# A GRU and a quantized feed-forward block: sums copied by another engine, x products begun during the load, arctanh by Newton steps

**Profiler page.** How to read it: one execution, slowest core, us unless ns; L and a number is a source line. 1 busy time by engine, 2 the same in 40 slices (tenths; PEclk the granted TensorE clock), 3 DMA queues, 4 the chain that set the end, 5 groups by cost and what they waited for, 6 DMA issues and landing times.

```text
span 303.4 us, 6660 instructions; the slowest of 8 cores (299.7 to 303.4 us)
## 1 busy us (share of the span) xinstructions
PE 194.8 (64%) x2546; PEld 84.1 (28%) x2546; DVE 204.8 (68%) x579; ACT 137.5 (45%) x325; POOL 102.1 (34%) x210
## 2 busy tenths in 40 slices
PE   2129379998999555565565555645728535788592
PEld 0004124343443222232232222221213111334241
DVE  0207866878556888866678888755647886488971
ACT  1000142354341555655535556555384645286930
POOL 1200202324222333345554444333313632257500
PEclk9999959999999999999999999997585995799988
DMA  4999991000000134320001453300000000000001
GB/s 88 326 326 342 343 278 59 2 2 3 1 2 2 23 136 157 131 114 2 4 0 63 137 163 129 141 0 0 2 0 1 3 1 0 2 0 0 0 25 53
DMA packets 6580, 23.23 MB, mean 77 GB/s; under 512 B 512, under 2 KB 904, under 8 KB 5392
## 3 DMA queue, kind: packets, MB, share of 16 engines
q1 hardware_dynamic: 6544, 22.76, 22.7%
HBM read 22.24 MB, written 0.52 MB: 75 GB/s over the span
## 4 chain that ended last, share of the span: by engine, by line
DVE 38%; PE 29%; ACT 16%; DMA 5%; issue 5%; POOL 3%; SPq 2%; DVEq 1%; POOLq 0%; ACTq 0%
PE bank L482 13%; PE bank L460 10%; ACT opened L657 6%; DVE inner L812 5%; DMA stage<-w_ih 5%; DVE inner L815 5%; DVE keep_new L819 5%; DVE share_new L824 4%; DVE change_hi L843 4%; DVE change_flat L839 4%; PE bank L547 3%; DVE whh_lo L886 2%; DVE gates L803 2%; ACT inner L659 2%; PE bank L475 2%
## 5 line engine op out<-in xcount | busy, mean ns | idle before, releaser
L482 PE MATMUL bank<-whh_hi,change_hi 128*32 128x384 f16 x848 | 47.8, 349 | 68.2 <-DVE change_hi L843 68.2
L327 POOL TENSOR_TENSOR share_old<-opened,hcur 128x128 f32<-128x128 f32 x52 | 25.7, 494 | 91.7 <-ACT opened L657 91.7
L460 PE MATMUL bank<-stage 128*32 128x384 f32 x512 | 49.3, 519 | 11.0 <-DMA stage<-w_ih 11.0
L657 ACT ACTIVATE opened<-bank,sc 128x256 f32<-128x256 f32 x53 | 25.1, 473 | 62.1 <-PE bank L482 62.1
L482 PEld LDWEIGHTS bank<-whh_hi,change_hi 128*32 128x32 f16 x848 | 19.2, 100 | 102.7 <-DVE change_hi L843 92.8
L475 PE MATMUL bank<-gates,by_c 128*32 128x384 f32 x424 | 47.7, 529 | 0.0
L342 POOL TENSOR_TENSOR hcur<-share_new,share_old 128x128 f32<-128x128 f32 x56 | 30.2, 539 | 47.7 <-DVE share_new L824 47.7
L659 ACT ACTIVATE inner<-inner 128x128 f32<-128x128 f32 x56 | 17.3, 309 | 46.6 <-DVE inner L815 46.6
L812 DVE SCALAR_TENSOR_TENSOR inner<-bank,sc,opened 128x128 f32<-128x128 f32 x53 | 18.5, 349 | 28.6 <-ACT opened L657 28.5
L754 ACT ACTIVATE raw<-raw,at 128x512 f32<-128x512 f32 x48 | 31.6, 706 | 0.0
L745 ACT ACTIVATE scr<-raw 128x512 f32<-128x512 f32 x48 | 29.4, 613 | 0.0
(11 more groups left out here) (145 smaller groups left out, 241.8 us busy)
## 6 DMA issues: line engine op xcount, KB each, us to landing
raw<-w SPq DMA_DIRECT2D x12, 1024.0 KB, 5.4
stage<-w_ih SPq DMA_DIRECT2D x4, 768.0 KB, 12.9
stage<-w_hh SPq DMA_DIRECT2D x3, 768.0 KB, 18.6
stage<-x_t SPq DMA_DIRECT2D x1, 1024.0 KB, 8.0
gains<-g SPq DMA_DIRECT2D x1, 1024.0 KB, 25.3
stage<-w_hh SPq DMA_DIRECT2D x2, 384.0 KB, 20.8
gains<-g SPq DMA_DIRECT2D x2, 256.0 KB, 25.4
stage<-x_res SPq DMA_DIRECT2D x1, 512.0 KB, 6.5
```

The costliest lines, as they stand in the source:

```text
L460: last = pe.matmul(x_bank[i % 2][tile(j), P:], xT[:, k, tile(place(i))], wih[:, k, j, :], start=(k == 0), stop=(k == KC - 1), skip_group_c ...
L482: last = pe.matmul(sum_bank[t % RING][tile(j), 0:G3], state[:, tile(k)], w[:, k, j, :], start=False, stop=False, skip_group_check=True)
L657: act.activation(opened[:, :], sums[:, P:G3], ACT.Sigmoid, scale=scale).then_inc(opened_done, 1)
```

**Starting point.**

| what | value |
|---|---|
| time, median of 3 | 304.98 us (304.88 to 304.99) |
| profiled execution: its own time / span of the slowest core | 305.24 us / 303.4 us |
| granted TensorE clock of the eight cores, mean | 0.922 to 0.939 |
| busy share of PE, DVE, ACT, POOL | 64%, 68%, 45%, 34% |
| chain that ended last: DVE, PE, ACT, DMA | 38%, 29%, 16%, 5% |
| keep_new, VectorE, 56 times | 467 ns each |
| share_new, VectorE, 56 times | 295 ns each |
| copy of the sums (keep_gates), VectorE, 32 times | 582 ns each |
| first change_hi (step 3) starts / first product ends | 44.0 us / 46.9 us |
| interval between two change_hi, steps 4 to 15, mean | 4.56 us (49.50 to 99.68 us) |
| the same, steps 16 to 22 | 3.59 us |
| the same, steps 25 to 37 | 3.69 us |
| the same, steps 45 to 47, where a product takes 1.50 us for 0.86 | 4.32 us |
| the same, 47 to 48, over the logarithm | 7.20 us (219.67 to 226.87 us) |

**Reference program.**

```python
def cell(h, x):                       # GRU, scanned over 512 time steps, D = 512
    i_r, i_z, i_n = jnp.split(x @ W_ih + b_ih, 3, axis=-1)
    h_r, h_z, h_n = jnp.split(h @ W_hh + b_hh, 3, axis=-1)
    r = jax.nn.sigmoid(i_r + h_r)
    z = jax.nn.sigmoid(i_z + h_z)
    n = jnp.tanh(i_n + r * h_n)
    return (1.0 - z) * n + z * h

def _rmsnorm(x, g):
    return g * (x * jax.lax.rsqrt(jnp.mean(x * x, axis=-1, keepdims=True) + EPS))
def _act_quant(x):                    # value of the straight-through form
    scale = 127.0 / jnp.clip(jnp.max(jnp.abs(x), axis=-1, keepdims=True), 0.0001, None)
    return jnp.clip(jnp.round(x * scale), -128, 127) / scale
def _ternary_quant(w):
    s = jnp.mean(jnp.abs(w))
    return jnp.round(jnp.tanh(w / (s + EPS))) * jnp.arctanh(s)
def _linear_bit(x, w, g):
    return jnp.einsum('bsd,od->bso', _act_quant(_rmsnorm(x, g)), _ternary_quant(w))

y = scan(cell, cond_2048, x)          # x is 4 x 512 x 512, hidden size H = 2048
h = jax.nn.silu(_linear_bit(y, w1, g1)) * _linear_bit(y, w2, g2)
out = x + _linear_bit(h, w3, g3)
```

**Change tried.**

- The five small loads are issued by ScalarE; SyncE begins with x and W_ih.
- The first five blocks of x products run together, each W_ih row block as it lands, in seven banks (x_home); eight blocks stand ahead of the recurrence, and the halves of the other eight are spread over steps 3 to 13.
- The bound on W_hh that sets its float16 scale is a sum of absolute values by ScalarE with accum_out in place of maxima by VectorE; the scale factor goes from 2^12 to 2^14. VectorE makes more of whh_hi, ScalarE less.
- keep_new is 1 - z by constants, and H_SCALE enters in share_new, which becomes a scalar_tensor_tensor.
- The kept sums are copied by ScalarE.
- arctanh of the three means: a rational first value and three Newton steps, tanh on ScalarE and the arithmetic on GpSimd, in steps 46 to 49; the logarithm is gone.
- A Silu of one element stands behind the last step.

```diff
...
     RING = 3
-    AHEAD = 5
+    AHEAD = 8
+    TOGETHER = 5
     G3 = 3 * P
...
-        X_JOBS = [(BLIND + i // 2, i % 2) for i in range(2 * (STEPS - AHEAD))]
+        X_JOBS = [(3, 0), (4, 0), (5, 0), (6, 0), (6, 1), (7, 0), (8, 0), (8, 1), (9, 0), (10, 0), (10, 1), (11, 0), (12, 0),
+                  (12, 1), (13, 0), (13, 1)]
         X_MATMULS = KC * KC
+        def x_home(i):
+            first = (x_bank[0], x_bank[1], h_bank[0], h_bank[1], sum_bank[2], sum_bank[0], sum_bank[1])
+            return first[i] if i < len(first) else x_bank[i % 2]
+        def x_before(i):
+            return i - 1 if i > TOGETHER + 3 else (i % 2 + 1 if i > TOGETHER + 1 else 0)
...
             if (t, late_part) in X_JOBS:
-                return AHEAD + X_JOBS.index((t, late_part)) // 2
+                n = X_JOBS.index((t, late_part))
+                return AHEAD + n // 2, n % 2
             return None
+        def x_ready(t):
+            return [AHEAD + n // 2 for n in range(1, len(X_JOBS), 2) if X_JOBS[n][0] == t]
...
         LOG = MEAN[-1] + 1
+        NEWTON = 3
...
         def _(sp):
-            sp.dma_start(h0[:, :], h0_t).then_inc(small_in, 16)
-            sp.dma_start(identf[:, :], ident).then_inc(small_in, 16)
-            sp.dma_start(b_in, b_rows).then_inc(small_in, 16)
-            sp.dma_start(b_to_in, b_to).then_inc(small_in, 16)
-            sp.dma_start(carry_h[:, :], carry).then_inc(small_in, 16)
             sp.dma_start(xT[:, :, :], x_t.rearrange("(k p) n -> p k n", p=P)).then_inc(x_in, 16)
...
         def _(pool):
-            for i, value in enumerate((1.0 / D, 1.0 / H, EPS, -0.5, 0.0, ROUND, 1.0)):
+            for i, value in enumerate((1.0 / D, 1.0 / H, EPS, -0.5, 0.0, ROUND, 1.0, -1.0)):
                 last = pool.memset(kconst[:, i:i + 1], value)
...
+            chained = [0]
+            def chain(ins):
+                chained[0] += 1
+                ins.then_inc(root_chain, 1)
+                pool.wait_ge(root_chain, chained[0])
+            def first_root():
+                pool.wait_ge(mean_sb, 3)
+                chain(pool.tensor_tensor(at[:, 5, :], at[:, 0, :], at[:, 0, :], ALU.mult))
+                chain(pool.tensor_scalar(at[:, 6, :], at[:, 5, :], -9.0, 15.0, ALU.mult, ALU.add))
+                chain(pool.tensor_tensor(at[:, 7, :], at[:, 6, :], kconst[:, 7:8].broadcast_to([P, 3]), ALU.pow))
+                chain(pool.tensor_scalar(at[:, 8, :], at[:, 5, :], -4.0, 15.0, ALU.mult, ALU.add))
+                chain(pool.tensor_tensor(at[:, 9, :], at[:, 8, :], at[:, 0, :], ALU.mult))
+                pool.tensor_tensor(at[:, 3, :], at[:, 9, :], at[:, 7, :], ALU.mult).then_inc(root_done, 1)
+            def next_root(n):
+                pool.wait_ge(root_tanh, n)
+                chain(pool.tensor_tensor(at[:, 5, :], at[:, 4, :], at[:, 4, :], ALU.mult))
+                chain(pool.tensor_scalar(at[:, 6, :], at[:, 5, :], -1.0, 1.0, ALU.mult, ALU.add))
+                chain(pool.tensor_tensor(at[:, 7, :], at[:, 6, :], kconst[:, 7:8].broadcast_to([P, 3]), ALU.pow))
+                chain(pool.tensor_tensor(at[:, 8, :], at[:, 0, :], at[:, 4, :], ALU.subtract))
+                chain(pool.tensor_tensor(at[:, 9, :], at[:, 8, :], at[:, 7, :], ALU.mult))
+                pool.wait_ge(root_done, n)
+                pool.tensor_tensor(at[:, 11 if n == NEWTON else 3, :], at[:, 3, :], at[:, 9, :], ALU.add)\
+                    .then_inc(root_done, 1)
...
                     keep_base(t + 1)
+                if t == LOG:
+                    first_root()
+                if LOG < t <= LOG + NEWTON:
+                    next_root(t - LOG)
                 if t == GAINS:
...
         def _(pe):
-            pe.wait_ge(const_done, 2)
-            def to_row(of, col, made, n):
+            def to_row(of, made, n):
...
+            def everywhere(col, n):
...
+            def x_matmul(i, k, j):
+                return pe.matmul(x_home(i)[tile(j), P:], xT[:, k, tile(place(i))], wih[:, k, j, :], start=(k == 0),
+                                 stop=(k == KC - 1), skip_group_check=True)
...
                 if part != 1:
-                    at_least(pe, x_sb, i - 1)
+                    at_least(pe, x_sb, x_before(i))
                 half = X_MATMULS // 2
...
                 for m in these:
-                    k, j = m // KC, m % KC
-                    last = pe.matmul(x_bank[i % 2][tile(j), P:], xT[:, k, tile(place(i))], wih[:, k, j, :],
-                                     start=(k == 0), stop=(k == KC - 1), skip_group_check=True)
+                    last = x_matmul(i, m // KC, m % KC)
                 if part != 0:
...
                     if t < STEPS:
-                        pe.wait_ge(x_sb, t + 1)
+                        pe.wait_ge(x_sb, t + 3 if t < BLIND + 2 else t + 1)
                     at_least(pe, gates_kept, c.stored(min(t - RING, LAST - 1)))
...
                 pe.wait_ge(S.xq_done, 2 * j + 2)
+                if S is ffn and j == 0:
+                    pe.wait_ge(const_done, 2)
                 xqT_bank = bank[XQ_BANK[j]][:, :].bitcast(BF16)
...
-            pe.wait_ge(small_in, 80)
-            pe.matmul(shift_bank[:, :], b_to_in, b_in, start=True, stop=True, skip_group_check=True).then_inc(bias_ps, 1)
-            pe.wait_ge(bias_sb, 1)
-            to_row(rowm[:, KC + 1:KC + 2], P, max_done, 1)
+            pe.wait_ge(const_done, 1)
             pe.wait_ge(x_in, 16)
-            for i in range(AHEAD):
-                if i == 0:
-                    for k in range(KC):
-                        pe.wait_ge(wih_in[k], 16)
-                if i == AHEAD - 1:
-                    pe.wait_ge(hscale_sb, 1)
-                    to_row(rowm[:, KC:KC + 1], P + 1, max_done, 2)
+            for k in range(KC):
+                pe.wait_ge(wih_in[k], 16)
+                for i in range(TOGETHER):
+                    for j in range(KC):
+                        last = x_matmul(i, k, j)
+                    if k == KC - 1:
+                        last.then_inc(x_ps, 1)
+                    if k == 1 and i == 1:
+                        pe.wait_ge(bias_sb, 1)
+                        to_row(rowm[:, KC + 1:KC + 2], max_done, 1)
+                    if k == 1 and i == TOGETHER - 1:
+                        everywhere(P, 1)
+                if k == 0:
+                    pe.wait_ge(small_in, 80)
+                    pe.matmul(shift_bank[:, :], b_to_in, b_in, start=True, stop=True, skip_group_check=True)\
+                        .then_inc(bias_ps, 1)
+            x_matmuls(TOGETHER, None)
+            x_matmuls(TOGETHER + 1, 0)
+            to_row(rowm[:, KC:KC + 1], max_done, 2)
+            x_matmuls(TOGETHER + 1, 1)
+            everywhere(P + 1, 2)
+            for i in range(TOGETHER + 2, AHEAD):
                 x_matmuls(i, None)
...
                 if t == BLIND:
-                    pe.wait_ge(whh_hi_done, KC)
+                    pe.wait_ge(whh_hi_done, KC + 1)
                 if mode != "blind":
...
                     products(t - 1, change_hi[:, (t - 1) % RING, :], whh_lo).then_inc(rest_ps, 1)
-                if (i := x_part(t, 0)) is not None:
-                    x_matmuls(i, 0)
+                if (job := x_part(t, 0)) is not None:
+                    x_matmuls(*job)
                 if t + 1 < MAIN:
...
                     shift(t + 1)
-                if (i := x_part(t, 1)) is not None:
-                    x_matmuls(i, 1)
+                if (job := x_part(t, 1)) is not None:
+                    x_matmuls(*job)
                 if t == TOKENS:
...
+            def keep_gates(t):
+                act.wait_ge(rest_ps, main_count.stored(t))
+                act.activation(gates[:, place(t), 0:G3], sum_bank[t % RING][:, 0:G3], ACT.Identity, scale=INV_C)\
+                    .then_inc(gates_kept, 1)
...
+            act.dma_start(h0[:, :], h0_t).then_inc(small_in, 16)
+            act.dma_start(identf[:, :], ident).then_inc(small_in, 16)
+            act.dma_start(b_in, b_rows).then_inc(small_in, 16)
+            act.dma_start(b_to_in, b_to).then_inc(small_in, 16)
+            act.dma_start(carry_h[:, :], carry).then_inc(small_in, 16)
             act.wait_ge(const_done, 1)
...
             act.wait_ge(table_set, 1)
+            def total_weight(n):
+                k, j = min(n, KC - 1), slice(0, KC) if n < KC - 1 else slice(KC // 2 * (n - KC + 1), KC // 2 * (n - KC + 2))
+                act.wait_ge(whh_in[n], 16)
+                act.activation(whh_hi[:, k, j, :], whh_raw[:, k, j, :], ACT.Abs,
+                               accum_out=rowm[:, n:n + 1] if n < KC else rowm[:, KC + 2:KC + 3]).then_inc(total_done, 1)
             for t in range(MAIN):
+                if t == 0:
+                    total_weight(0)
+                    total_weight(1)
+                if t == 1:
+                    total_weight(2)
+                if t == 2:
+                    total_weight(3)
+                    total_weight(4)
                 if t == BLIND:
```

(96 more changed lines are left out.)

**After the run.** The kernel now needs 2.8% less time.

| | before | changed |
|---|---|---|
| time, median of 8 runs | 304.88 us (304.29 to 304.99) | 296.28 us (295.63 to 297.05) |
| ratio, 95% interval | 1 | 0.972 (0.9706 to 0.9735) |
| profiled execution: its time / span of the slowest core | 305.24 / 303.4 us | 296.43 / 294.6 us |
| PE, DVE, ACT, POOL busy, us | 194.8, 204.8, 137.5, 102.1 | 196.2, 174.1, 154.2, 109.3 |
| granted TensorE clock of the cores | 0.922 to 0.939 | 0.915 to 0.937 |

The kernel became 8.6 us faster. Times are medians of fast runs; beside the first four experiments the kernel before took 305.28 us, and beside the last two it ran in the chip's slower state (316.9 us), so those two are set against the changed kernel's 296.28 us. Where the time went is read from the step marks: the start of each change_hi (the transposed input of the next step), on each of the eight cores.

What follows compares the result with a forecast made beforehand. A chain of 56 dependent steps, then the feed-forward part, was taken to bound the kernel, overlapped only by preparation. Sum: 305.0 - 6.3 - 4.5 - 2.9 + 1.3 + 0.6 = 293.2 us, range 289.2 to 297.5.

Steps and rivals of the forecast that it cites:

- The start: Up to the first real product: it ends at 40 to 41 us instead of 46.9, -6.3 us.
- The five issues of 0.4 us on SyncE's queue: Start: five small loads leave SP's queue, about 0.4 us each in the chain of waits, 2.1 us in all.
- Steps 4 to 14: Forecast as steps 3 to 14: fewer, spread half blocks and less DVE work, 4.56 us to about 4.1, -4.5 us.
- The arctanh: Step 46: three table loads of 1.28 us leave the chain, only tanh remains, -2.9 us.
- Its cost on GpSimd: GpSimd runs a chain of some 2.3 us in four steps, with about 1.5 us free: +1.3 us.
- keep_new and share_new: Recurrence steps: keep_new may shorten in later steps, share_new may lengthen by 0.03 to 0.06 us; near zero.
- The copies on ScalarE: They fit ACT's idle time except in steps 21 and 37, which hold both kinds of weight work: +0.6 us.
- The silu table: It was loaded while DVE still made scales, so the change gains nothing.
- The slow case: share_new 0.06 us more in 56 steps, sigmoids 0.3 later in 32, GpSimd 1 a step, load unmoved: about 306.

Runs made afterwards that it cites:

- the first four experiments: Each put back into the changed kernel: copies on VectorE 293.42 us; old keep_new and share_new 295.75; old x-product order 300.58; W_hh maxima on VectorE 301.29.
- the last two: Each put back into the changed kernel: arctanh by the logarithm, 298.16 us; the five small loads at the head of SyncE's queue, 297.99 us.

**Why the prediction was right, and where its sum was wrong.**

It forecast 293.2 us within 289.2 to 297.5 and a faster kernel; 296.28 us was measured for 304.88, 8.6 us less where 11.8 were forecast.

The main cause of the gain is that the recurrence starts 6.35 us earlier and then finds TensorE free. With one part of the change at a time put back into the changed kernel (296.28 us), VectorE's maxima of W_hh cost 5.0 us (301.29), the old order of the x products 4.3 (300.58), the logarithm with its table loads 1.9 (298.16), and the small loads ahead of the large ones 1.7 (297.99). Against them, the copies of the kept sums on ScalarE cost 2.9 us (293.42 with them on VectorE) and the new forms of keep_new and share_new 0.5 at the most (295.75, with runs that overlap). The sum, 12.9 - 3.4 = 9.5 us, is near the 8.6 measured; the parts overlap a little.

"Step t" below runs from the start of change_hi, the transposed input, of step t to that of the next, as a median of the eight cores.

- The start, -6.3 us, with the first product with W_hh ending at 40 to 41 us: measured -6.35 to the input of step 4, and 40.81 us for 47.08. The five issues of 0.4 us on SyncE's queue, said to be worth 2.1 us, are worth 1.7 in the time and 2.07 at the start. The forecast read 1.67 us of maximum in each of the three steps without W_hh; the third holds two of 0.87, 5.1 us in all. It also counted on running the first x blocks during the load, and that isn't shown to help the start: with the old order of x products, five blocks ahead in place of eight, step 4 begins 0.6 us earlier still. And it had no term for TensorE's clock. Before, and again with the maxima put back, every core was granted 0.50 from between 33 and 39 us to between 41 and 47 us; a block of x products in the way of the first product ran at 0.56 and took 4.83 us before, half a block at 0.50 took 2.77 with the maxima put back. In the changed kernel the clock stays at 1.00 there, so part of the start's gain is the clock's; how much, no run separates.
- Steps 4 to 14, -4.5 us: measured -4.49 (3.67 in steps 4 to 13 and 0.82 in step 14). The reason was right for the larger part, TensorE's queue: with only the x products put back, TensorE is busy 32.2 us of 35 again and steps 4 to 13 take 3.9 us more, though VectorE stays relieved. The relief of VectorE gave only the 0.82 us of step 14. The forecast's own figures, 4.56 us a step down to 4.1 over eleven steps, give 5.1 and not 4.5; a step measured 4.15.
- The arctanh, -2.9 us for three table loads of 1.28: measured -2.83. Its cost on GpSimd, +1.3, was oversized: 0.1 to 0.4 us in the steps that hold the chains. The first chain itself was judged right (2.3 us, measured 2.5); what isn't shown is why it costs so little, and the likely reason is that steps of 4.3 us leave GpSimd more room than the 1.5 us taken from steps of 3.6. The forecast didn't say how 1.3 follows from 2.3, 1.5 and four steps.
- keep_new and share_new, near zero: about right. share_new takes 0.06 us more in every step. keep_new no longer ends behind the tanh from step 24 on, and those steps take 3.65 us for 3.69, the longer share_new included.
- The copies on ScalarE, +0.6 us, is the term that failed: putting them back gave 2.9 us. The collisions were named rightly, the two steps in which ScalarE holds sums of |w| of one weight and tanhs of another, but they cost 0.46 us each and not 0.3. And each core pays once more, in one of the two: the longer step leaves TensorE idle for 2.20 us where other steps leave 1.52, its granted clock falls to 0.50 for 3.4 us, and the products take 1.46 us for 0.83, another 0.5 to 0.9 us. The forecast took a delay on ScalarE as worth its own length, no more. A further 1.6 us of the 2.9 come back from step 40 on, where only one copy is left; they belong to the next point.
- Not in the sum at all: from step 40 on the changed kernel loses about 2.9 us (0.73 in steps 40 to 46, 0.78 in steps 48 to 54 and 1.36 behind them). Two steps there, 43 and 54, are 0.36 us long by themselves (last section). Most of the rest goes with the clock. In these steps it changes between its two levels several times, first falling in step 44 or 45 before and in step 42 to 44 now, and cores of one and the same execution differ by it. Steps 40 to 46 on three cores of the changed kernel, and last on a core of the kernel with the copies on VectorE (stretch, length, busy time of PE, PEld, DVE, ACT, POOL, granted clock, DMA share, GB/s):

```profile
...
184.18:210.84 26.66, 15.30 (x192) 5.91 (x192) 13.82 (x53) 13.78 (x44) 10.02 (x21) 0.87 0.06 24
...
184.91:212.13 27.22, 16.84 (x192) 6.26 (x192) 13.81 (x54) 13.60 (x42) 10.05 (x21) 0.81 0.02 6
...
184.82:212.69 27.87, 17.53 (x192) 6.53 (x192) 13.83 (x54) 13.62 (x43) 10.04 (x21) 0.76 0.03 11
...
185.59:211.18 25.59, 13.00 (x192) 5.49 (x192) 14.84 (x55) 13.04 (x41) 10.12 (x21) 1.00 0.02 7
...
```

  The same work takes 26.66, 27.22 and 27.87 us as the mean granted clock is 0.87, 0.81 and 0.76, and 25.59 at 1.00 without the long step. Before, six cores took 26.5 us at 0.88 and two 27.1 at 0.81. The tail goes the same way: before, 42.9 to 43.3 us on six cores and 44.5 on the two with more of the lower clock; now 43.8 to 45.2. At the start of the feed-forward part the changed kernel's slowest core has

```profile
...
255.50:259.00 3.50, 3.50 (x11) 1.22 (x9) 2.06 (x3) 2.10 (x4) 2.43 (x4) 0.55 0.00 0
...
```

  and the kernel before, on a core whose tail is about of median length (43.1 us),

```profile
...
264.00:267.00 3.00, 3.00 (x15) 1.27 (x13) 1.93 (x3) 2.94 (x5) 2.20 (x4) 1.00 0.00 0
...
```

  The token transposes took 1.11 us for 0.66, and the first products of the feed-forward part run at the lower level. All seven kernels made from the changed one, itself among them, have tails of 44.1 to 45.0 us in the median. Why the clock falls earlier and stands lower there, no run isolates; that part stays open.
- The silu table, forecast to give nothing, was not tried alone; the tail shows no gain.
- The slow case, about 306 us, doesn't add up as told: its three prices (0.06 us in 56 steps, 0.3 in 32, 1 in four) in place of the +1.3 and +0.6 of the sum give 308.

That the sum came so near owes something to luck: GpSimd's cost was put about 1 us too high, and that offsets a part of what the copies and the steps from 40 on took.

**What to carry to other kernels.**

Before work is moved to an engine that is "45% busy", add it up in the one step that is fullest, not on average, and ask what TensorE's idle time becomes there: here a delay of 0.46 us cost 1.0 to 1.4 us where the clock fell with it. Where a dependent chain shares TensorE with filler, take filler out of the stretch that TensorE bounds: six half blocks of 1.3 us fewer in ten steps, and the others spread, gave 3.7 us. Running the first blocks during the load makes the room for that, even where it doesn't move the start. Undo each part of a bundled change once; here the best kernel is the changed one with one part taken back.

**What the runs showed of the hardware that was not expected.**

- A tensor_scalar of 128x128 float32 on VectorE with two scalars from memory (keep_new before) took 0.34 to 0.35 us in the 26 steps in which no GpSimd instruction ran beside it, and 0.48 to 0.61 us in the 30 in which one did, on the slowest core. With two constants it took 0.21 to 0.22 us in all steps but three. So its mean went from 467 to 233 ns for two reasons. It isn't every GpSimd instruction: with the old keep_new and share_new in the changed kernel it took 0.34 us in steps 47 and 48, with GpSimd busy beside it. One of the 30, with GpSimd beside it:

```profile
...
142.59 0.59 DVE L819 TENSOR_SCALAR keep_new<-opened,sc 128x128 f32<-128x128 f32 x1
142.64 0.46 POOL L335 TENSOR_TENSOR room_a<-share_old,base 128x128 f32<-128x128 f32 x1
...
```

- Some steps are 0.36 us long on all eight cores at the same t: steps 16, 43 and 54 in the changed kernel, 28 with the copies on VectorE, 3 with the maxima on VectorE. VectorE then starts an instruction 0.35 us later than usual after its last input, share_new in steps 16 and 54, change_flat in step 43; this timeline line of the changed kernel shows an idle time of 0.67 us, where the next step has 0.31:

```profile
...
96.75 0.35 DVE L921 SCALAR_TENSOR_TENSOR share_new<-inner,sc,keep_new 128x128 f32<-128x128 f32 x1 [0.67 <-ACT inner L727]
...
100.41 0.35 DVE L921 SCALAR_TENSOR_TENSOR share_new<-inner,sc,keep_new 128x128 f32<-128x128 f32 x1 [0.31 <-ACT inner L727]
...
```

  The place changes with the program and is the same on cores that start up to 2 us apart; its cause was not tried.
- TensorE's granted clock fell to 0.50 behind an idle time of 2.20 us in a loop whose steps just before left it idle for 1.52 us and held the full clock. It did so once per core in the changed kernel, in one of two steps with the same idle time, four cores in the first and four in the second; where the idle time was at most 1.74 us, in the kernel before and in the one with the copies on VectorE, it fell on none.
